# Order of tanh and the query copy, one search for two logits, and two-column inverse roots in a graph transformer layer

## The edit

ScalarE: the copy of the turned queries (`copy_q`) now comes before tanh, and tanh moves from behind the GELU of step 0 to step 1, ahead of its GELU. VectorE, `pick`: the second largest logit is read from the same sorted eight as the largest, so that the second `max` goes and the gap is formed right behind the first; the two picks are halved, and their sum and difference are formed. `weigh`: one operation, difference times tanh plus sum, in place of four. `rsqrt_scaled`: with two columns, each round has three operations over both columns in place of four over one column each.

```diff
-HEAD_LINKS = 29
-ROUTE_LINKS, PICK_LINKS = 9, 7
+HEAD_LINKS = 32
+ROUTE_LINKS = 7
...
-        top8 = small[:, 144:152]
+        top8 = small[:, 192:201]
...
-        top8b = small[:, 168:176]
...
-        route1 = small[:, 186:187]
-        route2 = small[:, 187:188]
...
-        comb_part = small[:, 208:216]
+        pick_both, pick_lead = small[:, 208:216], small[:, 144:152]
...
-                if e == 1 and nxt:
-                    copy_q(m + 1)
+                if e == 1:
+                    if nxt:
+                        copy_q(m + 1)
+                    act.wait_ge(gap_made, m + 1)
+                    act.activation(tanh_gap, gap, ACT.Tanh, scale=0.5).then_inc(tanh_made, 1)
                 gelu(m, e)
-                if e == 0:
-                    act.wait_ge(gap_made, m + 1)
-
-                    act.activation(tanh_gap, gap, ACT.Tanh, scale=0.5).then_inc(tanh_made, 1)
...
-                cols = [slice(n, n + 1) for n in range(v.shape[1])]
                 for three in (3.0, 3.0 * 2 ** 2, 3.0 * 16 ** 2):
-                    for n in cols:
-                        ins = dve.scalar_tensor_tensor(out=h[:, n], in0=z[:, n], scalar=v[:, n], in1=z[:, n],
-                                                       op0=ALU.mult, op1=ALU.mult)
-                    chain.link(ins, meanwhile)
-                    for n in cols:
-                        ins = dve.scalar_tensor_tensor(out=z[:, n], in0=h[:, n], scalar=-three, in1=z[:, n],
-                                                       op0=ALU.add, op1=ALU.mult)
-                    chain.link(ins, meanwhile)
+                    if v.shape[1] == 1:
+                        chain.link(dve.scalar_tensor_tensor(out=h, in0=z, scalar=v, in1=z, op0=ALU.mult, op1=ALU.mult),
+                                   meanwhile)
+                    else:
+                        chain.link(dve.tensor_tensor(h, z, v, ALU.mult), meanwhile)
+                        chain.link(dve.tensor_tensor(h, h, z, ALU.mult), meanwhile)
+                    chain.link(dve.scalar_tensor_tensor(out=z, in0=h, scalar=-three, in1=z, op0=ALU.add,
+                                                        op1=ALU.mult), meanwhile)
...
-                chain.link(dve.max(top8, logits), meanwhile)
+                chain.link(dve.max(top8[:, 0:EXPERTS], logits), meanwhile)
                 stand_alone(dve, passed)
-                chain.link(dve.max_index(top_i, top8, logits), meanwhile)
-                chain.link(dve.tensor_scalar(pick1, iota_e, top_i[:, 0:1], None, ALU.is_equal), meanwhile)
+                dve.tensor_tensor(gap, top8[:, 0:1], top8[:, 1:2], ALU.subtract).then_inc(gap_made, 1)
+                chain.link(dve.max_index(top_i, top8[:, 0:EXPERTS], logits), meanwhile)
+                chain.link(dve.tensor_scalar(pick1, iota_e, top_i[:, 0:1], 0.5, ALU.is_equal, ALU.mult), meanwhile)
                 chain.link(dve.scalar_tensor_tensor(out=rest, in0=pick1, scalar=-3.0e38, in1=logits,
                                                     op0=ALU.mult, op1=ALU.add), meanwhile)
                 stand_alone(dve, passed)
-                chain.link(dve.max(top8b, rest), meanwhile)
-                dve.tensor_tensor(gap, top8[:, 0:1], top8b[:, 0:1], ALU.subtract).then_inc(gap_made, 1)
-                chain.link(dve.max_index(top_ib, top8b, rest), meanwhile)
-                chain.link(dve.tensor_scalar(pick2, iota_e, top_ib[:, 0:1], None, ALU.is_equal), meanwhile)
-                assert chain.links == PICK_LINKS
+                chain.link(dve.max_index(top_ib, top8[:, 1:EXPERTS + 1], rest), meanwhile)
+                chain.link(dve.tensor_scalar(pick2, iota_e, top_ib[:, 0:1], 0.5, ALU.is_equal, ALU.mult), meanwhile)
+                dve.tensor_tensor(pick_both, pick1, pick2, ALU.add)
+                chain.link(dve.tensor_tensor(pick_lead, pick1, pick2, ALU.subtract), meanwhile)
+                assert chain.links == ROUTE_LINKS
 
             def weigh(b):
-                chain = Chain(route_chain, b * ROUTE_LINKS, PICK_LINKS)
+
                 dve.wait_ge(tanh_made, b + 1)
-                dve.tensor_scalar(route1, tanh_gap, 0.5, 0.5, ALU.mult, ALU.add)
-                chain.link(dve.tensor_scalar(route2, tanh_gap, -0.5, 0.5, ALU.mult, ALU.add))
-                chain.link(dve.tensor_scalar(comb_part, pick1, route1, None, ALU.mult))
-                dve.scalar_tensor_tensor(out=combine[b % 2], in0=pick2, scalar=route2, in1=comb_part,
+                dve.scalar_tensor_tensor(out=combine[b % 2], in0=pick_lead, scalar=tanh_gap, in1=pick_both,
                                          op0=ALU.mult, op1=ALU.add).then_inc(combine_made, 1)
-                assert chain.links == ROUTE_LINKS
                 dve.wait_ge(combine_made, b + 1)
...
+            dve.memset(top8[:, EXPERTS:EXPERTS + 1], 0.0)
```

More of the change, by code:

```diff
@@ L1190, in _ @@
                     act.activation(combine_t, turned[:, 0:P], ACT.Copy).then_inc(turn_read, 1)
-                if e == 1 and nxt:
-                    copy_q(m + 1)
-                gelu(m, e)
-                if e == 0:
+                if e == 1:
+                    if nxt:
+                        copy_q(m + 1)
                     act.wait_ge(gap_made, m + 1)
                     act.activation(tanh_gap, gap, ACT.Tanh, scale=0.5).then_inc(tanh_made, 1)
+                gelu(m, e)
                 if nxt:
```

## The computation

```python
xn = layernorm(x)
# graph part
neigh_mean = segment_sum(xn[src], dst) / max(degree, 1)
out = relu(concat(xn, neigh_mean) @ W + b)
gnn = out / max(norm(out), 1e-12)
# attention part, 8 heads of 32
q, k, v = split(xn @ Wqkv)
q = softmax(q, axis=-1) * SCALE            # over a head's 32 features
k = softmax(k, axis=nodes)
context = einsum('bhnd,bhne->bhde', k, v)
mixed = einsum('bhde,bhnd->bhne', context, q) @ Wout
mix = (mixed - mean) * rsqrt(var + 1e-5) * gamma
x = x + gnn + mix
# experts
tokens = layernorm(x)
logits = tokens @ router_w.T
rw, re = top_k(softmax(logits), 2)
rw = rw / rw.sum()                         # = sigmoid of the gap of the two logits
combine = zeros.at[re].set(rw)
out = tokens
for e in range(8):
    out += combine[:, e] * (gelu(tokens @ w1[e] + b1[e]) @ w2[e] + b2[e])
x = x + out
```

## The kernel as it stood

| What | Value |
|---|---|
| Median of 3 runs | 1750.6 us (1749.08 to 1752.95) |
| Profiled execution, its own time | 1752.14 us |
| Its span in the trace | 1750.1 us |
| TensorE (PE) matmuls busy | 1569.5 us, 90% |
| VectorE (DVE) busy | 1168.4 us, 67% |
| GpSimd (POOL) busy | 1200.2 us, 69% |
| ScalarE (ACT) busy | 815.8 us, 47% |
| Chain that ended last, by engine | PE 36%, DVE 30%, POOL 18%, issue 11%, ACT 2% |

### One profiled run, no edit

How to read it: one execution, slowest core, us unless ns; L and a number is a source line. 1 busy time by engine, 2 the same in 40 slices (tenths; PEclk the granted TensorE clock), 3 DMA queues, 4 the chain that set the end, 5 groups by cost and what they waited for, 6 DMA issues and landing times.

```text
span 1750.1 us, 35828 instructions
## 1 busy us (share of the span) xinstructions
PE 1569.5 (90%) x11799; PEld 1270.3 (73%) x11799; DVE 1168.4 (67%) x4349; ACT 815.8 (47%) x2067; POOL 1200.2 (69%) x1223
## 2 busy tenths in 40 slices
PE   1289989999989369999999999999999999999998
PEld 1066666668778248888878888888788888888877
DVE  9744444446554147777777777777777777777775
ACT  4744545444433115545454444545444554444443
POOL 1277777777777777777777777777777777777300
PEclk9999999999999569999999999999999999999999
DMA  6656656665555833444444444444443444444200
GB/s 210 214 174 184 187 179 189 183 193 155 149 141 153 265 111 114 123 124 124 124 124 124 122 125 123 124 125 122 123 120 116 118 122 124 119 123 121 78 19 9
DMA packets 140498, 239.69 MB, mean 137 GB/s; under 512 B 26638, under 2 KB 94654, under 8 KB 140318
## 3 DMA queue, kind: packets, MB, share of 16 engines
q0 software_dynamic: 58128, 158.81, 32.4%
q1 hardware_dynamic: 82190, 78.59, 14.0%
HBM read 205.21 MB, written 32.09 MB: 136 GB/s over the span
## 4 chain that ended last, share of the span: by engine, by line
PE 36%; DVE 30%; POOL 18%; issue 11%; ACT 2%; DMA 1%; DVEq 0%; POOLq 0%
POOL sb_ring L697 18%; PE ps_expert L993 9%; PE ps_hidden L982 7%; PE ps_proj L920 5%; DVE sb_small L1250 3%; PE ps_proj L947 3%; DVE sb_arena L1708 3%; PE ps_proj L950 2%; DVE sb_small L1254 2%; PE ps_hidden L873 2%; PE ps_zone L757 2%; DVE sb_arena L1607 1%; DVE sb_small L1615 1%; DVE sb_arena L1617 1%; DVE sb_arena L1605 1%
## 5 line engine op out<-in xcount | busy, mean ns | idle before, releaser
L697 POOL DMA_INDIRECT sb_ring<-xn_table,sb_idx x1211 | 1191.8, 984 | 437.4 <-issue 413.8
L993 PE MATMUL ps_expert<-sb_arena,sb_stage 128*128 128x256 f32 x1568 | 414.7, 387 | 16.1 <-DVE sb_arena L1708 15.2
L982 PE MATMUL ps_hidden<-sb_arena 128*128 128x128 f32 x3136 | 424.0, 278 | 0.0
L982 PEld LDWEIGHTS ps_hidden<-sb_arena 128*128 128x128 f32 x3136 | 398.6, 192 | 29.4 <-issue 14.0
L1172 ACT ACTIVATE sb_stage<-ps_hidden,sb_b_col 128x128 f32<-128x128 f32 x784 | 243.4, 362 | 277.3 <-PE ps_hidden L982 276.7
L993 PEld LDWEIGHTS ps_expert<-sb_arena,sb_stage 128*128 128x128 f32 x1568 | 267.5, 190 | 43.4 <-issue 22.7
L1708 DVE SCALAR_TENSOR_TENSOR sb_arena<-ps_expert,sb_stage,sb_arena 128x256 f32<-128x256 f32 x392 | 189.2, 483 | 53.0 <-PE ps_expert L993 37.9
L1437 DVE TENSOR_TENSOR sb_lo_onehot<-sb_iota,sb_lo_pairs 128x768 f16<-128x768 f16 (+1 forms) x128 | 67.2, 525 | 216.9 <-PE ps_expert L801 148.8
L811 PE MATMUL ps_zone<-sb_arena,sb_adjacency 128*121 128x256 f16 x784 | 189.3, 275 | 0.5 <-ACT sb_adjacency L1095 0.5
L813 PE MATMUL ps_zone<-sb_arena,sb_adjacency 128*121 128x257 f16 x784 | 189.6, 276 | 0.0
L1095 ACT ACTIVATE sb_adjacency<-ps_expert 128x275 f16<-128x275 f32 (+1 forms) x234 | 95.5, 421 | 64.0 <-PE ps_expert L801 63.6
(11 more groups left out here) (186 smaller groups left out, 2198.8 us busy)
## 6 DMA issues: line engine op xcount, KB each, us to landing
sb_ring<-xn_table,sb_idx POOLq DMA_INDIRECT x1211, 2.8
keys_values<-sb_stage SPq DMA_DIRECT2D x49, 256.0 KB
sb_stage<-keys_values SPq DMA_DIRECT2D x96, 128.0 KB, 2.8
sb_sums<-x SPq DMA_DIRECT2D x7, 896.0 KB, 11.2
sb_stage<-x SPq DMA_DIRECT2D x49, 128.0 KB
xn_transposed<-sb_stage SPq DMA_DIRECT2D x49, 128.0 KB, 2.7
sb_arena<-xn_transposed SPq DMA_DIRECT2D x49, 128.0 KB
sb_arena<-x SPq DMA_DIRECT2D x49, 128.0 KB
```

The source lines that it names most:

```text
L697: pool.indirect_dma_start(ring3[:, place, 0:2 * D], None, table, bass.IndirectOffsetOnAxis(tile_idx, 0)).then_inc(signal, 16)
L982: mm = pe.matmul(hidden[e % 2][:, j * P:(j + 1) * P], w1_sb[:, e, c, j * P:(j + 1) * P], halves(tokens_t[b % 2])[:, c, :], start=c == 0, s ...
L993: mm = pe.matmul(expert[e % 2][:, 0:D], halves(act_h[e % len(act_h)])[:, c, :], w2_sb[:, e, c, :], start=c == 0, stop=c == KC - 1, skip_gr ...
```

## Measured

Faster: a run takes 1.5% less time than it did.

The changed kernel takes 1725.5 us as the median of 4 runs (1722.7 to 1728.0), the kernel before 1751.5 us in the same company: a ratio of 0.9853, with a 95% interval from 0.9831 to 0.9874. That is 26 us less. The prediction was 1729 us, in a range from 1715 to 1743.

The account below looks back on a forecast made before the run. The prediction took a chain passing from TensorE to VectorE and back once in each of 49 blocks as the bound. Query copy 14 us plus roots 9 us made 23 us, a little discounted: 1729 us, range 1715 to 1743.

Parts of the forecast that it names:

- The query copy: ScalarE copies the queries before tanh, so TensorE's gap ahead of the mixing matmuls goes: 0.3 us a block, about 14 us.
- Weighing counts nothing, since TensorE carries the chain there: Picking and weighing save VectorE 0.7 us a block, but TensorE carries the chain at that point: counted as nothing.
- The roots: On VectorE's part of the chain, a round falls from 0.65 to about 0.58 us: 0.2 us a block, about 9 us.
- The gathers should not yet bind: GpSimd waits 0.5 us a block for ring slots, just above the 0.5 us to be gained; gathered rows add reserve.
- The rival: Added links in roots and picking cost more, TensorE's gap becomes another wait: 0.1 us more a block, 1756 us; slower 0.02.

## Looking back

### Why the prediction was right, and which step of it failed

**The outcome.** The change took 26 us off 1751.5 us. Its main cause is that VectorE's router work no longer holds up a block in two ways. The gap of the two largest logits comes right behind the first search, so tanh, and the query copy behind it on ScalarE, are early, and TensorE no longer stands before its mixing matmuls. And VectorE itself is through with picking and weighing sooner. The new picking and weighing alone gave 22 us (1750.4 to 1728.5). With the gap alone made early, and VectorE's program as long as before, the kernel gained 10.7 us (1751.2 to 1740.4); the other 11 us of the 22 are thus the shorter program. The traces say the same by the block: 22.60 us before, 22.37 with the early gap alone, 22.15 with the whole new picking and weighing. How these 11 us divide between the search that went and the three weighing operations that went was not tried.

**The query copy: right, and of about the forecast size.** The prediction put 14 us on TensorE's gap ahead of the mixing matmuls, 0.3 us a block. That wait went: the idle time put down to the copy, matmuls and weight loads together, fell from 44.3 us in 71 places to 0.2 us in one. Moving tanh behind the copy gave 11.7 us by itself, and making the gap early gave 10.7 us by itself, 0.24 and 0.23 us a block. The two are two ways to the same gain and don't add: with the old order of tanh and copy put back into the changed kernel it took 1727.2 us, the same within the intervals. The prediction counted this gain once, which was right.

**Weighing counts nothing, since TensorE carries the chain there: this step failed.** The prediction gave the 0.7 us a block that picking and weighing save on VectorE no worth. The runs showed them worth 11 us. Already before the change VectorE waited for the mixing matmuls, ahead of its first use of them, in only 8 of 49 blocks; in the others no wait is listed, so it was mostly the later one. With the copy early and weighing unchanged it waited in 1 of 49; with the new picking and weighing in 19. Timed from the scaling of the tokens, it took the mixed parts after 11.12 us before, 11.05 with the copy early alone, and 10.70 with the new picking and weighing. TensorE came to wait for the weights as well: with the copy early and weighing unchanged, idle time ahead of turning them rose from 0.5 to 8.7 us over the run, and the new weighing brought it down to 0.8. Which of these two paths carries more of the 11 us is not shown.

**The roots: right in kind, and not clearly off in size.** The prediction took 0.58 us for a round, 0.2 us a block, 9 us in all. The round measured 0.59 us in place of 0.65, which is 0.18 us a block, and the roots alone gave 6.4 us (1750.4 to 1744.0), with an interval from 5 to 11. On top of the new picking and weighing they gave only 1.3 us, which can't be told from nothing; there the gathers had begun to bind.

**The gathers should not yet bind: this step failed too.** The prediction took GpSimd's 0.5 us of waiting a block as a margin just above the 0.5 us to be gained, and trusted the rows already in the ring. GpSimd issues a gather every 1.25 us, and 17.6 of them a block make 22.0 us; blocks of the changed kernel last 22.1 us on average. It was enough that single blocks go faster: TensorE then waited for gathered rows at 6 places between 1000 and 1400 us, 4.6 us in all, and after the longest wait, 2.26 us, it ran at half the clock for 3.3 us, so that this block took 26.20 us. Spreading the same gathers over about one block more removed these waits and brought 1719.4 us. So about 6 us of the gain were given back.

**Why 1729 came out so near: in part by luck.** The sum was 14 for the copy and 9 for the roots, a little discounted. By the medians the copy came out some 3 us smaller and the roots some 3 us smaller; the shorter VectorE program was left out (about 11 us too little), and the gathers were taken as free (about 6 us too much). Errors on both sides so cancel for the most part. The copy's share, the shorter program and the roots, each as measured in the runs told here, come to 10.7 + 11.3 + 6.4 = 28 us; with the gathers spread the whole gain was 31 us, and with the gathers as they are it was 26. With an interval of some 3 us to either side of each run they can't be asked to sum more closely.

**The rival.** The fear was that more links in roots and picking would cost more than the operations removed, and that TensorE's gap would be replaced at once by a wait for another engine, to 1756 us. The roots now have nine operations in nine links where they had twelve in six, and alone they were 6.4 us faster, so the first did not happen. The second did in part: with the copy alone made early, VectorE's weighing was the next to be waited for. It made the gain smaller, but did not undo it.

### What to carry to other kernels

When a wait of the busiest engine is to be taken away, look at once for the engine that comes next to it at the same place: here ending the wait gave 0.23 us a block, and shortening the engine next to it, which the prediction had put at nothing, another 0.22 us. Two changes that both start the same copy earlier are one gain, not two, and a run of each alone shows it. And compare the new length of a loop with the fixed rate of every engine that runs beside it (here 17.6 gathers of 1.25 us); a mean margin near zero is no margin, since each single miss stalls TensorE and may cost clock as well.

### What the runs showed of the hardware

After TensorE had stood for 2.26 us, its granted clock was 0.50 of full speed, the 1.2 GHz level, for the next 3.3 us, where it was 1.00 before and after; a group of eight matmuls took 2.08 us in place of 1.05 to 1.16. The stall thus cost more than its own length: that block was 4.2 us over the usual 22.0. In the changed kernel with the old order of tanh and copy, a wait of 2.23 us at the same place was followed by 1.4 us at a clock of 1.00 and then by at least 3 us at 0.50 (1374 to 1377 us), so the fall can come with a delay. The waits of 0.59 to 0.77 us in that kernel had 4 us at 1.00 behind them. The Trainium skill, page "TensorE: Matmul & The Clock Gate", section "HAM oscillation — how this bites in real kernels", tells of the same pattern, waits for DMA that make the next matmuls run cold; the trace agrees.

For tiny VectorE operations the link, the wait for an operation's end before the next, counts more than the column. An operation on two columns takes 0.16 us, where one on one column took 0.15; operations that are each waited for start 0.19 to 0.20 us apart, while two independent ones with no wait between them start 0.07 us apart (the two closing operations of the roots, from the timeline of the changed kernel):

```profile
1210.74 0.15 DVE L1639 TENSOR_SCALAR sb_small<-sb_small 128x1 f32<-128x1 f32 x1
1210.81 0.14 DVE L1640 TENSOR_SCALAR sb_small<-sb_small 128x1 f32<-128x1 f32 x1
```

In the old roots the second linked pair of a round took 0.27 us to the next round (1222.62 to 1222.89):

```profile
1222.62 0.23 DVE L1254 SCALAR_TENSOR_TENSOR sb_small<-sb_small 128x1 f32<-128x1 f32 x2
1222.89 0.35 DVE L1250 SCALAR_TENSOR_TENSOR sb_small<-sb_small 128x1 f32<-128x1 f32 x2
```

So three linked operations, 3 x 0.195 us, in place of two linked pairs, 0.38 + 0.27 us, saved only 0.06 us a round. The Trainium skill, page "VectorE: DVE Perf Modes", section "Rules for kernel authors", advises to minimize the count of operations and not of semaphores. For operations this small the trace does not agree, and the measurement decides: of the 0.195 us from one linked operation to the next, about 0.12 us are gone where there is no wait between two (0.07 us), so here the waits are the larger part.
